# Attention kernel: maxima matmuls one piece at a time, probability sums in three blocks over two steps

## The diff under test

Each maxima matmul (a piece, one head) is now an entry of the stream by itself, and one follows each score. VectorE still waits for two pieces and reduces them in one operation (`GROUPS` is 2, 0, 2, 0). The sums alternate by the step's parity: in an even step two halves, after the second and after the fourth score; in an odd step one sum over all 512 queries, after the third score. In the last unit it is one sum per step, after the four scores. The lead of the maxima over the scores is 18 pieces where it was 10 pairs, the turn of the first maxima comes after 8 pieces where it came after 5 pairs, and the projection of V is spread over every third piece in place of every second pair.

```diff
--- before.py
+++ after.py
@@ -42,9 +42,10 @@
 QT = CH // P
 NU = NG * NCH
 LOADS = HALVES * 4
-LEAD = 10
-TURN_LEAD = 5
+LEAD = 18
+TURN_LEAD = 8
 TURN_STEPS = 3
+GROUPS = (2, 0, 2, 0)
 NCONST = 16 * 2 * HALVES
 CREDIT = 8
 MASK_BIAS = -1.0e30
@@ -673,16 +674,16 @@
     return [(i * CH, CH) for i in range(whole)], (nk - rest, rest)
 
 
-def max_pairs(nk):
+def max_stream(nk):
 
     whole, (_, rest) = piece_keys(nk)
     out = []
     for u in range(NU):
         for i in range(HP):
             for qt in range(QT):
-                out += [("part", u, i, qt, k) for k in range(len(whole))]
+                out += [("part", u, i, qt, k, e) for k in range(len(whole)) for e in range(HALVES)]
                 if rest and qt == 1:
-                    out.append(("rest", u, i, 0, len(whole)))
+                    out += [("rest", u, i, 0, len(whole), e) for e in range(HALVES)]
     return out, len(out) // NU
 
 
@@ -700,17 +701,20 @@
     whole, (rest_key, rest) = piece_keys(nk)
     NP = len(whole) + (rest > 0)
     items = HG * QT
-    stream, PER_UNIT = max_pairs(nk)
+    stream, PER_UNIT = max_stream(nk)
     FIRST = PER_UNIT + LEAD
-    assert PER_UNIT == 2 * KT
+    assert PER_UNIT == HG * KT
     turn_step = [(u - 1) * KT + KT - TURN_STEPS for u in range(NU)]
 
 
+    def turn_head(G):
+        return 2 + G % 2
+
     def turn_turn(u):
-        return u + (HG * turn_step[u] + HALVES if u else 0)
+        return u + (HG * turn_step[u] + turn_head(turn_step[u]) if u else 0)
 
     def score_turn(h):
-        return h + 1 + sum(HG * turn_step[u] + HALVES <= h for u in range(1, NU))
+        return h + 1 + sum(HG * turn_step[u] + turn_head(turn_step[u]) <= h for u in range(1, NU))
 
     with ExitStack() as ctx:
         m.uid += 1
@@ -725,14 +729,14 @@
         mparts = sb("mparts", [PARTS * items, 2, P], F32R)
         scores = ctx.enter_context(nc.psum_tensor(f"at{m.uid}_scores", [P, 3, CH], F32))
         acc = ctx.enter_context(nc.psum_tensor(f"at{m.uid}_acc", [P, CH], F32))
-        mxp = ctx.enter_context(nc.psum_tensor(f"at{m.uid}_mxp", [P, 2, HALVES, CH], F32))
+        mxp = ctx.enter_context(nc.psum_tensor(f"at{m.uid}_mxp", [P, 4, CH], F32))
         LAST = (NU - 1) * HG * KT
 
         def score_bank(h):
 
             if h < LAST:
                 return scores[:, score_turn(h) % 3, :]
-            return mxp[:, (h - LAST) % 7 // 2, (h - LAST) % 7 % 2, :] if (h - LAST) % 7 < 4 else scores[:, (h - LAST) % 7 - 4, :]
+            return mxp[:, (h - LAST) % 7, :] if (h - LAST) % 7 < 4 else scores[:, (h - LAST) % 7 - 4, :]
 
         def turn_before(h):
 
@@ -768,25 +772,24 @@
 
         @block.tensor
         def _(pe):
-            def take_pair(n):
-
-                what, u, i, qt, part = stream[n]
+            def take_piece(n):
+
+                what, u, i, qt, part, e = stream[n]
                 g = u % NG
-                pe.wait_ge(s_mt.sem, s_mt.at(n - 1))
+                rows = slice(HALF_ROWS * e, HALF_ROWS * e + MAX_ROW)
+                pe.wait_ge(s_mt.sem, s_mt.at(n - 3))
                 if n == u * PER_UNIT:
                     pe.wait_ge(s_q[u % QRING].sem, s_q[u % QRING].at(16 * LOADS * (u // QRING + 1)))
                     pe.wait_ge(s_k[g // 2].sem, s_k[g // 2].at(16 * LOADS))
-                for t in range(1 if what == "part" else QT):
-                    for e in range(HALVES):
-                        rows = slice(HALF_ROWS * e, HALF_ROWS * e + MAX_ROW)
-                        if what == "part":
-                            key, width = whole[part]
-                            last = pe.matmul(mxp[:, n % 2, e, 0:width], qst[rows, u % QRING, i, qt * P:(qt + 1) * P],
-                                             kst[rows, g, i, key:key + width], start=True, stop=True)
-                        else:
-                            last = pe.matmul(mxp[:, n % 2, e, t * rest:(t + 1) * rest],
-                                             qst[rows, u % QRING, i, t * P:(t + 1) * P],
-                                             kst[rows, g, i, rest_key:nk], start=True, stop=True)
+                if what == "part":
+                    key, width = whole[part]
+                    last = pe.matmul(mxp[:, n % 4, 0:width], qst[rows, u % QRING, i, qt * P:(qt + 1) * P],
+                                     kst[rows, g, i, key:key + width], start=True, stop=True)
+                else:
+                    for t in range(QT):
+                        last = pe.matmul(mxp[:, n % 4, t * rest:(t + 1) * rest],
+                                         qst[rows, u % QRING, i, t * P:(t + 1) * P],
+                                         kst[rows, g, i, rest_key:nk], start=True, stop=True)
                 last.then_inc(s_mx.sem, 1)
 
             def turn(u):
@@ -809,21 +812,21 @@
                 return pe.matmul(score_bank(h)[0:r, :], kst[rows, U % NG, j // 2, s * P:s * P + r],
                                  qst[rows, U % QRING, j // 2, :], start=True, stop=True)
 
-            def weigh(G, half):
+            def weigh(G, q0, q1):
 
                 U, s = divmod(G, KT)
                 g = U % NG
                 r = tile_rows(nk, s)
-                queries = slice(half * CH // 2, (half + 1) * CH // 2)
-                if half == 0:
+                queries = slice(q0, q1)
+                if q0 == 0:
                     pe.wait_ge(s_p.sem, s_p.at(score_turn(HG * G + HG - 1) + 1))
                     if s == 0:
                         pe.wait_ge(s_acc.sem, s_acc.at(U))
                 for j in range(HG):
                     last = pe.matmul(acc[32 * j:32 * j + 2 * DH, queries], vst[0:r, s, g * HG + j, :],
-                                     probs[0:r, G % 2, j, queries], start=(s == 0 and half == 0),
-                                     stop=(s == KT - 1 and half == 1))
-                if half == 1:
+                                     probs[0:r, G % 2, j, queries], start=(s == 0 and q0 == 0),
+                                     stop=(s == KT - 1 and q1 == CH))
+                if q1 == CH:
                     last.then_inc(s_av.sem, 1)
 
             def project_v(t):
@@ -841,8 +844,8 @@
                 if n == PER_UNIT + TURN_LEAD:
                     pe.wait_ge(s_tk.sem, s_tk.at(KT))
                     turn(0)
-                take_pair(n)
-                if n % 2 == 1 and t < KT:
+                take_piece(n)
+                if n % 3 == 2 and t < KT:
                     project_v(t)
                     t += 1
             assert t == KT
@@ -854,21 +857,25 @@
                 U, s = divmod(G, KT)
                 if s == 0:
                     pe.wait_ge(s_mi.sem, s_mi.at(32 * (U + 1)))
-                for j in (1, 0, 3, 2):
+                ahead = U < NU - 1
+                for k, j in enumerate((1, 0, 3, 2)):
                     score(U, s, j, h).then_inc(s_st.sem, 1)
                     order.append(j)
                     h += 1
-                    if j % HALVES and n < len(stream):
-                        take_pair(n)
+                    if n < len(stream):
+                        take_piece(n)
                         n += 1
-                    if G and j == 0:
-                        weigh(G - 1, 0)
-                    if j == 0 and G in turn_step[1:]:
+                    if ahead and G and G % 2 == 0 and k == 1:
+                        weigh(G - 1, 0, CH // 2)
+                    if ahead and G % 2 and k == 2:
+                        weigh(G - 1, 0, CH)
+                    if G in turn_step[1:] and k == turn_head(G) - 1:
                         turn(turn_step.index(G))
-                if G:
-                    weigh(G - 1, 1)
-            for half in range(2):
-                weigh(NU * KT - 1, half)
+                if ahead and G and G % 2 == 0:
+                    weigh(G - 1, CH // 2, CH)
+                if not ahead:
+                    weigh(G - 1, 0, CH)
+            weigh(NU * KT - 1, 0, CH)
 
 
         @block.scalar
@@ -896,7 +903,7 @@
                 r = tile_rows(nk, s)
                 act.wait_ge(s_av.sem, s_av.at(G - 1))
                 for h in range(HG * G, HG * G + HG):
-                    if h == HG * G + HALVES and G in turn_step[1:]:
+                    if h == HG * G + turn_head(G) and G in turn_step[1:]:
                         save_max(turn_step.index(G))
                     act.wait_ge(s_st.sem, s_st.at(score_turn(h) + 1))
                     nc.scalar.activation(probs[0:r, G % 2, order[h], :], score_bank(h)[0:r, :], ACT.Exp,
@@ -925,20 +932,29 @@
                                                in1=mcols[:, u % 2, 0, :].bitcast(F32), op0=ALU.mult,
                                                op1=ALU.subtract).then_inc(s_m2.sem, 1)
 
-            for n in range(len(stream)):
-                what, u, i, qt, part = stream[n]
-                if n == u * PER_UNIT:
+            n = 0
+            while n < len(stream):
+                what, u, i, qt, part, e = stream[n]
+                step = GROUPS[n % HG]
```

(24 more changed lines are left out.)

## What the kernel has to compute

```python
def _attn(q, k, v):                      # HEAD_DIM 16, 16 heads
    scale = 1.0 / math.sqrt(HEAD_DIM)
    scores = jnp.einsum('bqhd,bkhd->bhqk', q, k) * scale
    w = jax.nn.softmax(scores, axis=-1)
    out = jnp.einsum('bhqk,bkhd->bqhd', w, v)
```

## Where the time went without the edit

| what | value |
|---|---|
| median of 3 runs | 4416.07 us (4413.41 to 4418.09) |
| the profiled execution's own time | 4417.04 us |
| its span in the trace | 4415.2 us |
| TensorE busy | 4093.8 us, 93% of the span |
| VectorE busy | 3362.0 us, 76% |
| ScalarE busy | 2941.2 us, 67% |
| mean granted TensorE clock | 0.964 |
| maxima reductions (L934) | 2176 of 1224 ns, idle before them 164.1 us in all |
| exponentials (L902) | 4377 + 167 of 594 to 596 ns |

### Its profile

How to read it: one execution, slowest core, us unless ns; L and a number is a source line. 1 busy time by engine, 2 the same in 40 slices (tenths; PEclk the granted TensorE clock), 3 DMA queues, 4 the chain that set the end, 5 groups by cost and what they waited for, 6 DMA issues and landing times. The chain is left out here.

```text
span 4415.2 us, 80670 instructions
## 1 busy us (share of the span) xinstructions
PE 4093.8 (93%) x33368; PEld 1994.7 (45%) x33368; DVE 3362.0 (76%) x3912; ACT 2941.2 (67%) x5460; POOL 244.9 (6%) x192
## 2 busy tenths in 40 slices
PE   5899999879999897999988999879999997999998
PEld 3333333433333473333346678733333343333347
DVE  5899999489999457999943224479999947999954
ACT  2488888538888633888852323328888862888864
POOL 2000000100000111000010000020000012000012
PEclk9899999989999998999998989989999998999999
DMA  5200000130000013000000010040000004000000
GB/s 191 78 13 13 13 9 9 46 109 17 13 13 13 24 37 102 14 13 16 10 12 30 1 41 1 11 144 10 13 13 13 10 20 136 13 14 16 13 20 25
DMA packets 79388, 144.38 MB, mean 33 GB/s; under 512 B 15629, under 2 KB 33614, under 8 KB 76715
## 3 DMA queue, kind: packets, MB, share of 16 engines
q1 hardware_dynamic: 71144, 119.66, 8.7%
q10 hardware_dynamic: 7878, 19.57, 1.6%
HBM read 94.90 MB, written 44.27 MB: 32 GB/s over the span
## 5 line engine op out<-in xcount | busy, mean ns | idle before, releaser
L934 DVE TENSOR_REDUCE at_mpart<-at_mxp 128x2 f32<-128x1024 f32 x2176 | 2645.2, 1224 | 164.1 <-PE at_mxp L784 139.3
L902 ACT ACTIVATE at_probs<-at_scores 128x512 f32<-128x512 f32 (+1 forms) x4377 | 2375.4, 596 | 351.9 <-PE at_scores L809 263.9
L784 PE MATMUL at_mxp<-kst,qst 62*128 62x512 f32 x4352 | 1548.9, 456 | 97.4 <-PEq L474 61.2
L809 PE MATMUL at_scores<-qst,kst 64*128 64x512 f32 (+1 forms) x4377 | 1631.4, 452 | 1.0 <-ACT at_probs L902 1.0
L823 PE MATMUL at_acc<-at_probs,at_vst 128*32 128x256 f32 (+1 forms) x18176 | 1455.6, 392 | 36.6 <-ACT attn L879 22.6
L809 PEld LDWEIGHTS at_scores<-qst,kst 64*128 64x128 f32 (+1 forms) x4377 | 660.8, 184 | 885.3 <-ACT at_probs L902 824.0
L823 PEld LDWEIGHTS at_acc<-at_probs,at_vst 128*32 128x32 f32 (+1 forms) x18176 | 360.7, 108 | 833.2 <-ACT at_probs L902 420.5
L784 PEld LDWEIGHTS at_mxp<-kst,qst 62*128 62x128 f32 x4352 | 618.1, 188 | 164.3 <-issue 87.5
L1077 DVE RECIPROCAL op_rd<-op_po 128x16 f32<-128x16 f32 x80 | 18.6, 233 | 232.8 <-PE op_po L1030 232.6
L1771 DVE TENSOR_TENSOR ex_hid_low<-ctxT,ex_hid_high 128x512 fp32r<-128x512 f32 x56 | 38.7, 691 | 140.5 <-ACT ex_hid_high L1706 140.5
L388 POOL TENSOR_SCALAR nm_xn<-x_sb,x_mean_var,nm_rstd 128x256 f32<-128x256 f32 x32 | 41.9, 1318 | 1801.6 <-DVE nm_rstd L369 1801.6
(11 more groups left out here) (233 smaller groups left out, 3885.3 us busy)
## 6 DMA issues: line engine op xcount, KB each, us to landing
q_parts<-pj_parts SPq DMA_DIRECT2D x40, 512.0 KB, 3.6
qst<-q_parts SPq DMA_DIRECT2D x300, 64.0 KB
k_parts<-pj_parts SPq DMA_DIRECT2D x34, 512.0 KB, 3.4
qst<-q_parts SPq DMA_DIRECT2D x300, 32.0 KB
kst<-k_parts ACTq DMA_DIRECT2D x12, 400.2 KB
kst<-k_parts SPq DMA_DIRECT2D x12, 400.2 KB
kst<-k_parts ACTq DMA_DIRECT2D x8, 512.0 KB
kst<-k_parts SPq DMA_DIRECT2D x8, 512.0 KB
```

The costliest lines, as they stand in the source:

```text
L784: last = pe.matmul(mxp[:, n % 2, e, 0:width], qst[rows, u % QRING, i, qt * P:(qt + 1) * P], kst[rows, g, i, key:key + width], start=True, ...
L809: return pe.matmul(score_bank(h)[0:r, :], kst[rows, U % NG, j // 2, s * P:s * P + r], qst[rows, U % QRING, j // 2, :], start=True, stop=True)
L902: nc.scalar.activation(probs[0:r, G % 2, order[h], :], score_bank(h)[0:r, :], ACT.Exp, scale=1.0 / DH ** 0.5).then_inc(s_p.sem, 1)
L934: nc.vector.reduce_max(mpart[:, u % 2, :, i * QT + qt, part], mxp[:, n % 2, :, 0:whole[part][1]], AX).then_inc(s_mt.sem, 1)
```

## Forecast, written ahead of the run

TensorE bound before; the split pair's ring through VectorE's banks would bound after, 5.52 us per two steps against 4.90. 290 us plus about 10 at starts, less 1.2 per attention, gave 4705 us, between 4590 and 4800.

## Measured

Run time went up by 7.5%.

| | before | after |
|---|---|---|
| median | 4416.65 us | 4747.3 us (4741.75 to 4752.46, 4 runs) |
| ratio, 95% interval | | 1.0753 [1.0736, 1.077] |
| span of the profiled execution | 4415.2 us | 4744.6 us |

The account below looks back on a forecast made before the run.

Parts of the forecast that it names:

- The ring that was forecast: Steady part of attentions: bank release, split pair around the whole sum, three more reductions; 5.52 us per two steps, 4.90 before.
- The cost per two steps: Middles of attentions: 0.6 us over 240 double steps in self-attentions, 0.5 over 292 in cross-attentions, 290 us in all.
- VectorE's real pace: VectorE's reductions: 1.226 us each looks full, but with pairs waiting one can follow another after 1.13 us.
- The starts: Starts of the attentions: V's projection splitting pairs adds about 10 us.
- The ends: Each attention: a lead one pair shorter returns 1.2 us.
- The gain from fewer switches: Steady part on TensorE: one of four half-sum switches per two steps removed, 0.36 us off 4.90.
- its strongest other way: VectorE's buffers carry the split pair, only the removed switch counts: 190 us less, about 4225 us; chance of faster 0.08.
- One step: Steady part: VectorE's ring through the four banks, 5.52 us, sets the time of two steps; no other ring was forecast.

## Looking back

### Why the prediction was right, and where its terms missed

**The main cause.** In odd steps the change puts the whole sum over all 512 queries between the two maxima matmuls (pieces) that VectorE reduces in one operation, and the first of them has to wait for a PSUM bank, with the sum and all later matmuls waiting behind it. With half sums back in every step the kernel took 4449 us in place of 4747 (4416 before). With the change's TensorE program left alone and the third and fourth piece of every step reduced singly, so that banks come free sooner, it took 4395.7 us. So what makes the kernel slower is the wait for a bank ahead of the sum, and neither the long sum itself nor the order of the matmuls once banks come free in time. The split pair is one part of that wait: with the two pieces around the whole sum alone reduced singly the kernel took 4613.8 us, 133 of the 331 us less.

**The ring that was forecast is the one in the trace.** The forecast followed a chain that closes on itself: a bank comes free, the first piece of the split pair is computed into it, the sum and the second piece follow, VectorE reduces the pair, and three reductions later the bank is free again. It put 2.03 us from the free bank to the reduction and 3.49 us on the three reductions, 5.52 us for two steps (an even and an odd one, a double step). The trace after has 0.05 us from the free bank to the first piece, 2.05 from there to the reduction (302.73 to 304.78), 3.49 for three reductions (to 308.27), and a repeat after 5.60. The cost per two steps was forecast as 0.6 us in self- and 0.5 in cross-attentions; the middles of the attentions grew by 153.3 us over 240 double steps (0.64) and 157.4 over 292 (0.54), 311 us where 290 were forecast. (The middle is the stretch of an attention from its first score to its last maxima matmul, the start what lies between first maxima and first score, the end what lies between last maxima and last sum.)

**VectorE's real pace was read rightly.** Reductions of 1.226 us that stood back to back looked like a full engine, but six in 6.87 us at the start gave 1.13 us from one to the next. After the change four take 4.62 us, (4.62 - 1.226) / 3 = 1.13 again. The Trainium skill's Perfetto Trace Analysis says, in its section Optimizing Scalar/DVE Operations, that the fixed overhead of such an operation shows in a profile at about twice the time for which the engine is busy with it, since the half in which the write is acknowledged overlaps with the next instruction; the overlap of 0.10 us here, 1.13 beside 1.226, agrees with that in kind.

**The starts were undersized.** The forecast gave about 10 us, without a working, for V's projection splitting pairs at the starts of the five attentions. They grew by 37.8 us, and with the projection put back between whole pairs the kernel got 47 us faster. In the first attention VectorE's waits at the start went from 7.3 to 15.4 us and back to 7.5. It is the same mechanism as in the middle: the first piece of a pair waits for its bank, a block of the projection stands ahead of the second, and VectorE idles for 1.02 us in each round of three reductions.

**The ends were undersized too, the other way.** One pair less of lead was to give back 1.2 us per attention; from the last maxima to the last sum each attention became 4.3 to 5.2 us shorter, 23.3 in all. The whole sums of the last unit lie in that stretch as well; the two were not taken apart. As this miss is the other way from those of the starts (28 us) and the middles (21 us), it is in part luck that the sum came within 42 us of the measured time.

**The gain from fewer switches was hardly seen.** The forecast had 0.36 us per two steps from three blocks of sums in place of four, and as its strongest other way 4225 us if nothing waited. With the waits for banks removed by single reductions, the middle of the first attention took 581.9 us where it was 592.8 before, 0.09 us per double step. The half sum of even steps waits 0.20 us there for the exponential of the fourth score, which the whole sum makes late; the forecast had no term for that wait. By these two numbers the switch itself may be worth some 0.3 us (an estimate, 0.09 + 0.20); no run has three blocks and neither wait.

**One step was incomplete.** That ring was taken for the only bound. With it loosened by single reductions in odd steps alone, two steps still took 5.33 us and the kernel 4613.8 us, where 4430 were expected: the piece ahead of the whole sum waited for the reduction of the pair four pieces earlier, and that pair comes late itself, as it stands in TensorE's list behind the whole sum before it and a half sum that waits 0.21 us for an exponential. With a half sum in place of the whole one between the pieces, and halves everywhere else, the kernel took 4644 us, again more than the 4510 that the first ring alone gave. That run's trace has a pair reduced 0.87 + 1.23 us after its score starts, and before the change two half steps of 1.22 us gave it 2.45, so some 0.3 us was all that a piece could come early.

**Not the clock.** Over 250 to 650 us the granted clock of TensorE is 1.00 before and after.

### To carry to other kernels

When a consumer takes two results in one operation, keep the two producers side by side in the producer's list; anything long between them lengthens the time for which both buffers are held, and with two pairs of buffers, as here, that set the pace (5.60 us for two steps in place of 4.90). Before matmuls are regrouped to save switches, count how much earlier each one comes to its buffer than the consumer can free it: an in-order engine that waits there holds up work that needs no buffer at all. A smaller operation on the consumer can be worth its overhead: two single reductions of 0.68 us in place of every other one of 1.22 turned 4747 us into 4396 here. The Trainium skill's Perfetto Trace Analysis, Optimizing Scalar/DVE Operations, says that breaking up instructions may help where an engine isn't saturated and makes others wait, and these runs agree: VectorE was busy for 69% of the span after the change, and breaking up its reductions took 352 us off.

### What the runs showed that was not expected

Splitting the pairs by a half sum of 0.57 us cost 195 us, two thirds of the 298 us for a whole sum of 1.00 us there: much of the price is that the piece comes early to its bank, and less of it how long the sum lasts. In the first attention of that run it comes 0.92 us behind the first score, where 0.58 do without a wait; the difference is 0.34 us, and 532 such waits would be 181 us (an estimate). And a kernel with 998 reductions more than the change (3174 of the one group where the profile had 2176, at a mean of 882 ns in place of 1220) is 7.4% faster than it.
